# A vision transformer tower without the identity products that TensorE ran between its stages

## The diff under test

The 14 identity products between the two pipelines of a layer and the 6 after them are left out, in each of the four layers. Nothing reads their results.

```diff
         def _(pe):
-            def keep_warm(bank, steps):
-
-                for _ in range(steps):
-                    pe.matmul(ps[:, bank, 0:128], ident, ident, start=True, stop=True)
-
             def products(q, part):
...
                 diagonal((2, keys), (2, tokens), (3, scores), (6, mixed), (7, attention_out), (8, mlp_variance),
                          (11, lambda c: hidden(c) if c < 3 else None))
-                keep_warm(3, 14)
                 diagonal((0, lambda c: hidden(c + 3) if c + 3 < NCH else None), (0, mlp_out), (5, lambda c: stream_variance(c, n(NCH))))
-                keep_warm(0, 6)
             final_pe(pe)
```

## What the kernel has to compute

```python
for i in range(4):
    h = _ln(x, attn_ln_g[i], attn_ln_b[i])
    q, k, v = jnp.split(h @ Wqkv[i], 3, axis=-1)          # then to 4 heads
    a = jax.nn.softmax(jnp.einsum('bhqd,bhkd->bhqk', q, k) * scale, axis=-1)
    o = jnp.einsum('bhqk,bhkd->bhqd', a, v)               # then heads side by side
    x = x + o @ Wo[i] + bo[i]
    h = _ln(x, ff_ln_g[i], ff_ln_b[i])
    x = x + jax.nn.gelu(h @ W1[i] + b1[i], approximate=False) @ W2[i] + b2[i]
```

## Baseline

| | before |
|---|---|
| device time, median of 3 | 421.16 us (419.37 to 424.27) |
| the profiled execution | 422.74 us, its span 421.0 us |
| mean granted TensorE clock | 0.971 of full |
| TensorE busy (products) | 364.2 us, 86% |
| ScalarE busy | 288.1 us, 68% |
| VectorE busy | 256.9 us, 61% |

### Its profile

The page is one execution under the profiler, slowest core; times in us unless marked ns, Lnnn a source line. Parts: engine busy times, 40 slices in busy tenths (PEclk is TensorE's granted clock), DMA queues, the critical chain, the costliest instruction groups (busy, mean ns, idle before and its releaser), DMA issues.

```text
span 421.0 us, 9392 instructions
## 1 busy us (share of the span) xinstructions
PE 364.2 (86%) x3812; PEld 318.6 (76%) x3812; DVE 256.9 (61%) x620; ACT 288.1 (68%) x639; POOL 49.6 (12%) x63
## 2 busy tenths in 40 slices
PE   2669899985899898999889998989989896688894
PEld 2569889974799777899778998679977786674572
DVE  2997867764687525978138783468752487523505
ACT  3258899857886578876688866788657754206665
POOL 4230004201111000111001110011110011120000
PEclk9989999997999999999999999999999999959997
DMA  8999898300000000000000000000000000000001
GB/s 332 429 430 419 332 341 294 152 2 0 2 2 3 0 2 2 2 0 2 2 0 2 2 2 2 1 2 2 3 0 2 2 2 2 2 0 0 2 2 53
DMA packets 4539, 29.74 MB, mean 71 GB/s; under 512 B 785, under 2 KB 1809, under 8 KB 2321
## 3 DMA queue, kind: packets, MB, share of 16 engines
q1 hardware_dynamic: 4496, 29.14, 17.5%
HBM read 28.57 MB, written 0.56 MB: 69 GB/s over the span
## 4 chain that ended last, share of the span: by engine, by line
PE 63%; ACT 18%; DVE 13%; issue 3%; DMA 2%; SPq 0%; DVEq 0%
PE ps L941 8%; PE ps L920 7%; PE ps L931 7%; PE ps L902 5%; PE ps L776 4%; PE ps L960 4%; ACT arena L621 3%; PE ps L764 3%; PE ps L385 3%; PE ps L970 3%; DVE arena L1003 2%; PE ps L911 2%; PE ps L424 2%; ACT arena L724 2%; DMA hbd<-in_pk 2%
## 5 line engine op out<-in xcount | busy, mean ns | idle before, releaser
L776 PE MATMUL ps<-arena,wp 128*64 128x128 f32 x768 | 49.7, 289 | 10.6 <-DMA arena<-in_x 8.6
L776 PEld LDWEIGHTS ps<-arena,wp 128*64 128x64 f32 x768 | 45.3, 146 | 12.5 <-DVE wp L994 10.3
L621 ACT ACTIVATE arena<-arena 128x3072 f32<-128x3072 f32 x16 | 44.2, 2763 | 13.4 <-DMA arena<-in_x 13.2
L1132 DVE STREAM_TRANSPOSE pt<-pn 64x512 f32<-64x512 f32 x64 | 44.9, 702 | 1.0
L1173 POOL TENSOR_TENSOR pn<-arena,ri 128x272 f32<-128x272 f32 x32 | 20.9, 652 | 183.8 <-DVE ri L1124 183.8
L902 PE MATMUL ps<-arena,mu_all 128*128 128x136 f32 x256 | 38.7, 295 | 0.0
L941 PE MATMUL ps<-arena,vo_all 128*128 128x136 f32 x256 | 36.1, 284 | 2.4 <-ACT arena L724 1.7
L1003 DVE TENSOR_TENSOR arena<-arena 128x1536 f32<-128x1536 f32 x16 | 28.1, 1756 | 14.6 <-ACT arena L621 14.4
L920 PE MATMUL ps<-arena,hbd 128*64 128x68 f32 x512 | 31.5, 228 | 5.1 <-ACT arena L709 5.1
L941 PEld LDWEIGHTS ps<-arena,vo_all 128*128 128x128 f32 x256 | 31.9, 190 | 4.8 <-ACT arena L724 4.8
L920 PEld LDWEIGHTS ps<-arena,hbd 128*64 128x64 f32 x512 | 26.9, 135 | 10.9 <-ACT arena L709 8.7
(11 more groups left out here) (190 smaller groups left out, 737.7 us busy)
## 6 DMA issues: line engine op xcount, KB each, us to landing
arena<-in_x SPq DMA_DIRECT2D x16, 1536.0 KB, 9.0
pt<-in_pk SPq DMA_DIRECT2D x1, 1280.0 KB, 14.0
pk<-in_pk SPq DMA_DIRECT2D x1, 642.0 KB, 10.1
pk<-in_pk SPq DMA_DIRECT2D x1, 606.0 KB, 7.6
out<-arena SPq DMA_DIRECT2D x8, 68.0 KB, 1.7
hbd<-in_pk SPq DMA_DIRECT2D x1, 408.0 KB, 3.3
hbd<-in_pk SPq DMA_DIRECT2D x1, 384.0 KB, 8.2
wimg<-x SPq DMA_DIRECT2D x2, 4.2 KB, 1.9
```

Source lines behind the costliest of these rows:

```text
L621: act.activation(sqp[:, q % 2, :], xin[:, q % RING, :, :].rearrange("p k n -> p (k n)"), ACT.Square).then_inc(s["squares"], 1)
L776: mm = pe.matmul(ps_patch(c)[64 * f:64 * f + 64, :], wp[:, HALF * h2 + j, :], xin[:, q % RING, j, f * PC:(f + 1) * PC], start=(h2 == 0 and ...
L1132: dve.transpose(pt[r, 4 * c:4 * c + 4, j, :], pn[r, 16 * c:16 * c + 16, :].rearrange("p (i g) k -> p i (g k)", i=4)).then_inc(s["pt"], 1)
```

## Timing with the edit

New time over old: 1.056, so slower.

Without the identity products the kernel takes 445.75 us (median of 4 runs, 441.66 to 446.71), against 420.65 us before in the same comparison (419.37 to 424.27): 25.1 us more, ratio 1.056, 95% interval 1.051 to 1.062. Throughout, the times are medians of all executions, while the ratios and intervals leave out those over 1.5% slower than the fastest of the same kernel. The profiled execution took 446.71 us, its span is 444.9 us, and the mean granted clock fell from 0.971 to 0.882.

What follows compares the result with a forecast made beforehand. The prediction took TensorE to bound the stretch where the change acts. Two clock falls in four layers, near 8 us, less 0.4 us of gain, gave 429 us, range 420 to 440 us; slower by over 1% 0.65.

Steps and rivals of the forecast that it cites:

- The 3.12 us on the chain are not a gain: Middle of layer 1: removing 3.12 us of identity products gives back 0.2 us a layer at most, since hidden(3) awaits Gelu.
- The 6 products at the end are beside the path: End of a layer: the first scores wait for ScalarE until 219.42 us whether the six products are there or not.
- The gap lets the clock fall: Middle of each layer: about 2.95 us of idle TensorE drops the clock to 1.2 GHz, taken as two falls in four layers.
- A fallen stretch lasts 7 to 10 us and costs 3.5 to 5 us: MLP work behind the gap: 7.1 us of TensorE on the path, nothing hiding a slower clock; two falls cost near 8 us.
- The strongest way to the other side: Around each gap, dense products keep the clock at 2.4 GHz: no fall costs anything, 420.5 us; within 1% given 0.28.

## Looking back

### Why the prediction was wrong about the size

The direction was right (slower), and the time was not: 429 us forecast, at most 440, 445.75 us measured. Two terms were too small: how often the clock falls, and what one fall costs.

**The main cause is the clock of TensorE.** Without the identity products TensorE idles for 2.70 us in the middle of each layer while ScalarE finishes the last variance, loads its Gelu table and computes a first Gelu; the granted clock falls from 1.00 to 0.50, and a chunk of the MLP goes from 1.04 to 1.86 us. The clock is at 0.50 for 78.5 us in the four middles together, and the MLP stages with the stretches behind them, where it is down, account for 22.6 of the 23.9 us between the two spans. With the 14 middle products alone put back the kernel took 422.8 us against 421.7 before. With only the 6 at a layer's end put back it took 438.0 us. With the 14 instructions there but cut to 4 rows and 4 columns, so that TensorE has next to no work all the same, it took 442.8 us.

**"The 3.12 us on the chain are not a gain": right in size, with one wait misread.** The forecast said that the chain of waits passes through the identity products only because they end at the same moment as the wait for Gelu, with 0.2 us a layer to be had at most. With 7 of the 14 products left the clock stayed up, and the MLP half of a layer (from one table load of ScalarE to the next) took 7.34 us in place of 7.53: 0.19 us. The chain showed 3.12 us of TensorE; what it hid was ScalarE's 1.28 us table load and the Gelus behind it, on a path nearly as long. The forecast had `hidden(3)`, the first product behind the gap, wait for the Gelu of chunk 1 and so start 2.17 us after the table load began. It waits for that of chunk 0 and starts 1.92 us after it; the idle time is 2.70 us, not 2.95. That the gain is still only 0.19 us is luck: the first four records of `hidden(3)` take 0.70 us on the chain from a standstill, where they took 0.47 us right behind the identity products.

**"The 6 products at the end are beside the path": right while the clock stays up.** With them out and the 14 kept, ratio 0.997, interval 0.993 to 1.002. With the 14 out they are not free to remove: 438.0 us with the 6 in, 445.75 us with them out.

**"The gap lets the clock fall": right as a mechanism, wrong in the count.** The forecast took two falls in four layers. There were four in the profile after, four with the 6 kept, four with the cut products, and none with 7 of the 14 left, where the gap was 1.14 us. With four falls in place of two, at the 4 us forecast for each, the sum would have been some 437 us. I took it for a matter of luck how a gap of nearly 3 us lies. But all twelve gaps of 2.70 us in three kernels (the change, only the 6 kept, and the one without identity products and with a wider second product) had a fall. A likely reason is that the stretch just ahead of the gap is thin as well: in layer 1 of the kernel with only the 6 kept, the clock fell 0.5 us after the last product. The Trainium skill (TensorE: Matmul & The Clock Gate, section "HAM oscillation — how this bites in real kernels") describes such a fall over waits of some 3 to 5 us for DMA between bursts of products, with the next burst starting at the low clock. In this trace a wait of 2.70 us for ScalarE was enough, and in layer 1 the next burst still ran its first 0.45 us at 1.00 before it went on at 0.50; the measurement decides.

**"A fallen stretch lasts 7 to 10 us and costs 3.5 to 5 us": the other term that was mis-sized.** The stretches lasted 17.1 to 23.9 us. Layer 1 lost 3.2 us in its MLP half and 2.0 us behind it, where the last variances and the first products of the next layer still ran at 0.50; the fourth lost 3.3 and 3.2 us. I had taken the length from another stage of the same kernel, 10 us in the final attention, and had not asked whether another stage would do the same. By the same page of the Trainium skill (section "What's actually happening") activity releases the throttle. Here the profile shows TensorE busy for 17.0 of the 17.1 us at 0.50 in layer 1, so a full busy row did not bring the clock back sooner, and the measurement decides. With the MLP's second product in a form that fills all 128 columns (and has the identity as weights), the clock fell as often but was back after 3.4 to 6.8 us, and leaving the identity products out cost 7.5 us (425.6 against 418.1) in place of 25.1. In the product's own form the length varied: with the 14 products cut to 4 columns it was 6.8, 6.8, 20.5 and 23.9 us. Why a stretch lasts 7 us in one layer and 20 in another stays open.

The sums, by the traces: 78.5 us at 0.50 in the middles for 23.9 us of span; 51.2 us for 16.9 us with the 6 kept (span 437.9 against 421.0); 58.0 us for 17.4 us with the cut products (438.4 against 421.0); 20.5 us for 7.2 us with the wider second product, identity products out against in (423.8 against 416.6). That is 0.30 to 0.35 us lost for each microsecond at 0.50, not the 0.5 that the forecast took. Part of each stretch lies where ScalarE is on the chain and not TensorE (in layer 1, 1.4 us from 225.30 us on). The rate is rough, as the stretch in the final stage differs by up to 7 us between these kernels. The forecast was 2 falls of some 4 us; it was 4 falls of 5.2 to 6.5 us.

**The strongest way to the other side**, a clock that stays up and 420.5 us, did not come about with a gap of 2.7 us, and is what happened with a gap of 1.14 us: 420.9 us.

### What to carry to other kernels

Before taking out work that nobody reads, look at what the granted clock does without it: a chain of waits through such work shows neither a gain nor its purpose. Price a fall of the clock by how often the gap occurs times how long TensorE stays down in the stage behind the gap, not in another stage, and leave a wide range: here that length went from 3.4 to 23.9 us behind the same kind of gap. Filler need not close the gap, only shorten it (here 7 products did as well as 14), and it must be work: 14 products of 4 columns did nothing.

### What was not expected of the hardware

- A full busy row of TensorE in the profile does not mean that the clock comes back soon: it stayed at 0.50 for 17.1 us in layer 1, over a row of products of which those with 64 columns of weights were about a third of the time (0.65 of 1.86 us a chunk). In the form with 128 columns and identity weights it was back after 3.4 us in this layer. With the 64-column products and the 14 filler products cut to 4 columns it was back after 6.8 us, so the form is not the whole cause.
- The clock can fall before TensorE is idle: with the 14 filler products cut to 4 columns it fell 0.22 us before the idle time began in layer 1, and 0.37 us before in layer 2.
- The narrow second product costs time at full clock too. With all identity products in place, the MLP half of a layer took 7.20 us with the second product widened to 128 columns, 7.53 us in the narrow form, and the kernel 418.1 against 421.3 us (ratio 0.994, interval 0.990 to 0.997). On the chain of waits a chunk takes 0.46 + 0.46 us in the wide form and 0.66 + 0.38 us in the narrow one. The timeline of the narrow form has TensorE's weight loads of L960 begin after 0.18 us of idle time in each chunk; that the change of width between products causes this is not shown. The halves make 4 x 0.33 = 1.3 us of the 3 us, and the stretches from the load back to the next Gelu, 48.2 in place of 48.7 us, another 0.5 us each.
